# Softmax denominators of all heads as rows of one PSUM bank, contexts and Wo per 128 targets

### What is the reference?

```python
q = (ht @ Wq + bq) / sqrt(64); k = hs @ Wk + bk; v = hs @ Wv + bv   # hs, ht: layer norms, 4096 x 512
logits = where(edge_mask != 0, q k^T, -1e30)          # per head, 4096 x 4096
probs = softmax(logits); ctx = probs @ v
ht = layer_norm(ht + ctx @ Wo + bo)
out = layer_norm(x + ht + gelu(ht @ W1) @ W2)
```

### What does the change do?

The denominators of all 8 heads become rows of one PSUM bank `den_ps`: for each pair and head one product with a block of 32 columns of `ones` as weights, into 32 of the bank's partitions, pairs 0 and 1 first, pairs 2 and 3 added on top with a block whose second column is one. The inverses are taken from that bank in four pieces of 128 targets. A spread covers all four pairs of 128 targets; context, its split and Wo go by 128 targets too. `acc_ps` is copied to SBUF by ScalarE. The high and low parts of Wo are made during period 6 and no longer behind the last unit; Wo is loaded a period earlier. The guard against overflow reads a block of 128x1024 instead of 128x64.

```diff
-    for task, b in ((("D", 0), 6), (("B", 0), 0), (("B", 1), 1), (("D", 1), 6), (("B", 2), 0), (("B", 3), 1)):
-        put(task, b)
...
-    den, rden = (mem["den"][:, i] for i in range(2))
+    rden, den = (mem["rows"][:, i] for i in range(2))
+    acc_sb = mem["w12_raw1"][:, 4:6].rearrange("p f (m t) -> p (f m) t", t=T)
...
+    den_ps = s_ps[:, 1]
...
+    WO_HI = (UNITS * (LAST - 1) + 5, UNITS * (LAST - 1) + 9)
+    WO_LO = (UNITS * (LAST - 1) + 6, UNITS * (LAST - 1) + 10)
...
+    def den_row(m, h):
+
+        return 32 * (2 * (m % 2) + h) + m // 2
...
-            if p == LAST - 1:
+            if p == LAST - 2:
                 sp.wait_ge(x_lo_ok, QT * NC)
                 sp.dma_start(wo_raw[:], io["Wo"].rearrange("(k p) n -> p k n", p=P)).then_inc(late_in, 16)
...
+        for zeros in (slice(1, 2), slice(32, 33), slice(34, HD)):
+            pool.memset(ones[:, zeros], 0.0).then_inc(ident_ok, 1)
...
-            elif task[0] == "D":
-                to = den[:, pair_of(task)].rearrange("p m q h -> p (m q h)")
-                act.copy(to, result[:, 0:to.shape[1]]).then_inc(act_took, 1)
-            else:
-                act.copy(sums[:, task[1], 0], result).then_inc(act_took, 1)
...
-        def context(m):
-
-            act.wait_ge(ctx_raw_ok, m + 1)
-            act.activation(ctx[0][:, m], sums[:, m, 1], ACT.Identity, bias=bv[:, m:m + 1]).then_inc(ctx_ok, 1)
+        def copy_acc(m):
+
+            act.wait_ge(pv_ok, UNITS * LAST + QT * (m + 1))
+            if m == 0:
+                wait_filled(act, ("K", LAST, PAIRS - 1))
+            act.copy(acc_sb[:, m], acc_ps[:, m]).then_inc(acc_ok, 1)
+
+        def context(q):
+
+            act.wait_ge(ctx_raw_ok, q + 1)
+            cols = slice(q * P, (q + 1) * P)
+            for m in range(PAIRS):
+                act.activation(ctx[0][:, m, cols], sums[:, 0, q % 2, m * P:(m + 1) * P], ACT.Identity,
+                               bias=bv[:, m:m + 1]).then_inc(ctx_ok, 1)
+
+        def copy_den():
+
+            act.wait_ge(rden_ok, QT)
+            act.copy(den, den_ps).then_inc(acc_ok, 1)
...
+            if u in WO_HI:
+                out_weights_hi(WO_HI.index(u))
+
+        for m in range(PAIRS - 1):
+            copy_acc(m)
...
-        out_weights_hi(0)
-        out_weights_hi(1)
-        take(("D", 0))
+        copy_acc(PAIRS - 1)
         split(0)
-        take(("B", 0))
-        take(("B", 1))
         context(0)
-        take(("D", 1))
         context(1)
-        take(("B", 2))
-        take(("B", 3))
+        copy_den()
         context(2)
         context(3)
         split(1)
...
-        def inverse_den(task):
-            dve.wait_ge(act_took, place[task] + 1)
-            dve.reciprocal(rden[:, pair_of(task)], den[:, pair_of(task)]).then_inc(rden_ok, 1)
+        def inverse_den(q):
+            dve.wait_ge(den_ok, 1)
+            dve.reciprocal(rden[:, q * P:(q + 1) * P], den_ps[:, q * P:(q + 1) * P]).then_inc(rden_ok, 1)
...
-        def context(m):
-            dve.wait_ge(act_took, place["B", m] + 1)
-            dve.wait_ge(pv_ok, UNITS * NC)
-            dve.tensor_tensor(sums[:, m, 1], acc_ps[:, m], sums[:, m, 0], ALU.mult).then_inc(ctx_raw_ok, 1)
-
-        def context_lo(m):
-            dve.wait_ge(ctx_ok, m + 1)
-            dve.scalar_tensor_tensor(ctx[1][:, m], sums[:, m, 1], bv[:, m:m + 1], ctx[0][:, m].bitcast(F32),
-                                     ALU.add, ALU.subtract).then_inc(ctx_lo_ok, 1)
+        def context(q):
+            dve.wait_ge(spread_ok, q + 1)
+            if q == 0:
+                dve.wait_ge(acc_ok, PAIRS)
+            if q > 1:
+                dve.wait_ge(ctx_ok, PAIRS * (q - 1))
+                dve.wait_ge(ctx_lo_ok, PAIRS * (q - 1))
+            dve.tensor_tensor(sums[:, 0, q % 2].rearrange("p (m t) -> p m t", m=PAIRS), acc_sb[:, :, q * P:(q + 1) * P],
+                              w_ps[:, q % 2].rearrange("p (m t) -> p m t", m=PAIRS), ALU.mult).then_inc(ctx_raw_ok, 1)
+
+        def context_lo(q):
+            cols = slice(q * P, (q + 1) * P)
+            for m in range(PAIRS):
+                dve.wait_ge(ctx_ok, PAIRS * q + m + 1)
+                dve.scalar_tensor_tensor(ctx[1][:, m, cols], sums[:, 0, q % 2, m * P:(m + 1) * P], bv[:, m:m + 1],
+                                         ctx[0][:, m, cols].bitcast(F32), ALU.add, ALU.subtract).then_inc(ctx_lo_ok, 1)
 
         def guard():
 
-            dve.wait_ge(rden_ok, 2)
-            dve.reduce_max(worst[:, 0:1], mem["den"][:].rearrange("p i m q h -> p (i m q h)"), AX_X).then_inc(guard_ok, 1)
+            dve.wait_ge(rden_ok, QT)
+            dve.wait_ge(acc_ok, PAIRS + 1)
+            dve.reduce_max(worst[:, 0:1], mem["rows"][:, 0:2].rearrange("p i t -> p (i t)"), AX_X).then_inc(guard_ok, 1)
...
+            if u in WO_LO:
+                out_weights_lo(WO_LO.index(u))
+        inverse_den(0)
+        inverse_den(1)
         context(0)
         context(1)
         context_lo(0)
-        inverse_den(("D", 1))
         context_lo(1)
+        inverse_den(2)
+        inverse_den(3)
         context(2)
...
-        def denominators(task):
-            result = free_bank(task)
-            if task[1] == 0:
+        def denominators(half):
+
+            if half == 0:
                 pe.wait_ge(exp_ok, 2 * (len(units) - 1))
-            pairs = range(PAIRS)[pair_of(task)]
-            for i, m in enumerate(pairs):
-                pe.wait_ge(added, last_add(m))
-                for q in range(QT):
-                    for h in range(2):
-                        at = 2 * QT * i + 2 * q + h
-                        last = pe.matmul(result[:, at:at + 1], sums[:, m, h, q * P:(q + 1) * P], ones[:, 0:1], start=True, stop=True)
-            last.then_inc(filled, 1)
-
-        def spread_inverse(m):
-
-            pe.wait_ge(rden_ok, 1 if m < PAIRS - 1 else 2)
-            if m < 2:
+                pe.wait_ge(ident_ok, 12)
+            pe.wait_ge(added, last_add(2 * half + 1))
+            for m in (2 * half, 2 * half + 1):
+                for h in range(2):
+                    rows = slice(den_row(m, h) // 32 * 32, den_row(m, h) // 32 * 32 + 32)
+                    last = pe.matmul(den_ps[rows], ones[:, 32 * half:32 * half + 32], sums[:, m, h],
+                                     start=(half == 0), stop=(half == 1))
+            if half == 1:
+                last.then_inc(den_ok, 1)
+
+        def spread_inverse(q):
+
+            pe.wait_ge(rden_ok, q + 1)
+            if q < 2:
                 pe.wait_ge(exp_ok, 2 * len(units))
-            result = free_bank(("B", m))
-            for q in range(QT):
+            else:
+                pe.wait_ge(ctx_raw_ok, q - 1)
+            for m in range(PAIRS):
                 for h in range(2):
-                    last = pe.matmul(result[h * HD:(h + 1) * HD, q * P:(q + 1) * P],
-                                     rden[:, m, q, h:h + 1].broadcast_to([P, HD]), ident[:], start=True, stop=True)
-            last.then_inc(filled, 1)
+                    row = den_row(m, h)
+                    last = pe.matmul(w_ps[h * HD:(h + 1) * HD, q % 2, m * P:(m + 1) * P],
+                                     ident[:, row:row + 1].broadcast_to([P, HD]), rden[:, q * P:(q + 1) * P], start=True, stop=True)
+            last.then_inc(spread_ok, 1)
...
-            pe.wait_ge(ctx_lo_ok, m + 1)
+            pe.wait_ge(ctx_lo_ok, PAIRS * q + m + 1)
             if (m, q) == (0, 0):
                 pe.wait_ge(w_lo_ok["dve"], len(WEIGHTS) + 2)
-            if (m, q) == (0, 1):
-                pe.wait_ge(ctx_raw_ok, 2)
-            if (m, q) == (0, 2):
-                wait_taken(pe, ("D", 1))
+            if (m, q) == (0, 3):
+                pe.wait_ge(acc_ok, PAIRS + 1)
...
-        denominators(("D", 0))
+        denominators(0)
         products(len(units) - 2)
         products(len(units) - 1)
+        denominators(1)
         spread_inverse(0)
         spread_inverse(1)
-        denominators(("D", 1))
-        spread_inverse(2)
-        spread_inverse(3)
-        for m in range(PAIRS - 1):
-            for q in range(2):
-                attention_out(m, q)
-        for q in range(2):
-            attention_out(PAIRS - 1, q)
-        for q in range(2, QT):
+        for q in range(QT):
             for m in range(PAIRS):
                 attention_out(m, q)
+            if q == 0:
+                spread_inverse(2)
+                spread_inverse(3)
```

More of the change, by code:

```diff
@@ L1236, in fast_regions @@
     sb("top", [P, 4, PAIRS])
-    sb("den", [P, 2, PAIRS, QT, 2])
     sb("worst", [P, 4])
@@ L1340, in fast @@
     edge_ok, scores_ok, exp_ok, prob_ok, pv_ok, added = (sem(n) for n in ("edge_ok", "scores_ok", "exp_ok", "prob_ok", "pv_ok", "added"))
-    seed_ok = nc.alloc_semaphore("f_seed_ok")
+    seed_ok, acc_ok = (nc.alloc_semaphore("f_" + n) for n in ("seed_ok", "acc_ok"))
     top_row_ok, top_ok, top_turned, top_all, shift_ok = (sem(n) for n in ("top_row_ok", "top_ok", "top_turned", "top_all", "shift_ok"))
```

(28 more changed lines are left out.)

### What did one profiled run look like?

One profiled execution on the slowest core, in us unless ns is written; L12 is line 12 of the kernel. 1 busy time (PEld: TensorE's weight loads), 2 busy tenths in 40 slices (PEclk: granted clock), 3 DMA queues, 4 the chain that ended last, 5 costly groups with the idle time before them and its releaser, 6 DMA issues.

```text
span 593.2 us, 9337 instructions; the slowest of 8 cores (590.8 to 593.2 us)
## 1 busy us (share of the span) xinstructions
PE 557.0 (94%) x3559; PEld 375.0 (63%) x3559; DVE 458.6 (77%) x546; ACT 311.4 (52%) x382; POOL 71.4 (12%) x58
## 2 busy tenths in 40 slices
PE   4898989999999999999999999999999988999992
PEld 1666547666566566566566566666545878888871
DVE  5867687789999889998988999888889385334444
ACT  2575444666555656655666565655599323443320
POOL 2420001001001000100100000000000133434411
PEclk9998999999999999999999999999999698999997
DMA  8851254312313132330322121030080207000002
GB/s 229 266 156 60 15 149 73 109 54 72 54 56 108 4 90 54 73 92 23 102 23 70 50 25 38 0 107 1 5 281 0 72 22 263 2 0 2 0 1 75
DMA packets 35789, 42.67 MB, mean 72 GB/s; under 512 B 17347, under 2 KB 17347, under 8 KB 35738
## 3 DMA queue, kind: packets, MB, share of 16 engines
q1 hardware_dynamic: 35738, 42.01, 25.7%
HBM read 40.72 MB, written 1.11 MB: 71 GB/s over the span
## 4 chain that ended last, share of the span: by engine, by line
PE 85%; DVE 6%; ACT 4%; issue 3%; DMA 0%; ACTq 0%; POOLq 0%; POOL 0%; SPq 0%; DVEq 0%
PE f_w_ps L2253 28%; PE f_acc_ps L2319 17%; PE f_s_ps L2307 15%; PE f_acc_ps L2429 8%; PE f_acc_ps L2439 3%; PE f_w_ps L2235 3%; PE f_s_ps L2439 3%; ACT f_prob L1806 2%; PE f_s_ps L2338 2%; PE f_w_ps L2226 1%; PE f_w_ps L2307 1%; PE f_acc_ps L2274 1%; DVE f_stats L1867 1%; ACT f_v L1721 1%; PE f_acc_ps L2368 1%
## 5 line engine op out<-in xcount | busy, mean ns | idle before, releaser
L1806 ACT ACTIVATE f_prob<-f_s_ps,f_top,f_x_scale 128x1024 f32<-128x1024 f32 x121 | 146.2, 1208 | 123.4 <-PE f_s_ps L2307 103.4
L2253 PE MATMUL f_w_ps<-f_wkv,f_zt 64*128 64x512 f32 x768 | 182.1, 391 | 0.0
L2253 PE MATMUL f_w_ps<-f_zt,f_wkv 64*128 64x512 f32 x720 | 176.4, 391 | 0.0
L1981 DVE TENSOR_TENSOR f_prob<-f_prob,f_edge 128x1024 f32<-128x1024 f32 x120 | 146.7, 1223 | 36.1 <-ACT f_prob L1806 35.4
L2000 DVE TENSOR_TENSOR f_sums<-f_sums,f_prob 128x1024 f32<-128x1024 f32 x120 | 147.0, 1225 | 5.3 <-ACT f_prob L1806 0.7
L2253 PEld LDWEIGHTS f_w_ps<-f_wkv,f_zt 64*128 64x128 f32 x768 | 137.8, 186 | 10.3
L2253 PEld LDWEIGHTS f_w_ps<-f_zt,f_wkv 64*128 64x128 f32 x720 | 133.4, 186 | 16.2 <-DVE f_kst L1958 0.3
L2319 PE MATMUL f_acc_ps<-f_prob,f_v 128*64 128x512 f32 x512 | 125.7, 612 | 0.0
L2307 PE MATMUL f_s_ps<-f_q,f_kst 64*128 64x512 f32 x726 | 111.4, 408 | 6.8 <-ACT f_prob L1806 6.8
L2307 PEld LDWEIGHTS f_s_ps<-f_q,f_kst 64*128 64x128 f32 x726 | 65.6, 184 | 66.1 <-ACT f_prob L1806 29.8
L2319 PEld LDWEIGHTS f_acc_ps<-f_prob,f_v 128*64 128x64 f32 x512 | 31.3, 137 | 59.6 <-issue 54.6
(11 more groups left out here) (137 smaller groups left out, 473.9 us busy)
## 6 DMA issues: line engine op xcount, KB each, us to landing
f_xt<-in_xt SPq DMA_DIRECT2D x32, 256.0 KB, 3.8
f_adj<-in_adj_t SPq DMA_DIRECT2D x16, 512.0 KB, 4.0
f_w_raw<-in_w SPq DMA_DIRECT2D x4, 2048.0 KB, 13.6
f_z<-in_x SPq DMA_DIRECT2D x28, 256.0 KB, 2.6
f_ht<-in_h_target SPq DMA_DIRECT2D x4, 256.0 KB, 4.5
f_sums<-in_Wq SPq DMA_DIRECT2D x2, 512.0 KB, 7.3
f_v<-in_x SPq DMA_DIRECT2D x1, 1024.0 KB, 11.2
f_sums<-in_Wk SPq DMA_DIRECT2D x2, 512.0 KB, 15.1
```

The lines of the kernel that those rows point to most:

```text
L1806: act.activation(prob[:, u % PR], score_banks(u)[:], ACT.Exp, bias=top[:, 3, m:m + 1], scale=scale).then_inc(exp_ok, 2)
L1981: dve.tensor_tensor(prob[:, u % PR], prob[:, u % PR], edge[:, p % 2, j].unsqueeze(1).broadcast_to([P, 2, T]), ALU.mult).then_inc(prob_ok, 1)
L2253: last = pe.matmul(task_bank(task), x, y, start=((part, k, i) == (0, 0, 0)), stop=False)
```

### What were the times without the change?

| | |
|---|---|
| median of 3 runs | 594.75 us (594.36 to 595.1) |
| profiled execution, its own time | 595.3 us |
| span of its slowest core | 593.2 us (cores 590.8 to 593.2) |
| PE busy | 557.0 us, 94% |
| DVE busy | 458.6 us, 77% |
| ACT busy | 311.4 us, 52% |
| POOL busy | 71.4 us, 12% |
| chain that ended last | PE 85%, DVE 6%, ACT 4%, issue 3% |

### What was predicted before the run?

TensorE was taken as almost always busy, mostly on waste, after the last scores. Wo would move from 474.3 to 465.2 us, VectorE work leaving about 5.3 us of gain: 589.5 us, range 587.0 to 592.5.

### What happened to the run time?

The edit saved 0.95% of the run time.

The changed kernel takes 589.23 us (median) against 595.04 us before, a ratio of 0.9905 (95% interval 0.9889 to 0.9921): 5.8 us less. In some executions of every kernel the cores of one die show a lower granted clock and the time is longer (two of the five of the changed kernel, 629 and 642 us); only the others are compared here. The profiled execution's slowest core spans 586.9 us, against 593.2 us.

A forecast was written before the change was run, and what follows sets the result against it.

The forecast's parts named there:

- the norm: Normalisation of the first two target tiles, behind Wo: ended at 485.6 us before, should end near 480.3, about 5.3 us gained.
- 24 one-column denominator products: After the last scores: they take 7.86 us, clock falls to 0.50, context products behind take 3.68 us; most of it removed.
- Column tiles: First denominators become four 512-column products on separate column tiles; if side by side, each half takes an estimated 1.0 us.
- The way to the other side: Denominator tiles do not overlap (+5 us), gaps between spreads keep the clock low into Wo (+2 us): 596.5 us; slower 0.05.
- Start of Wo: Behind denominators, inverses and spreads: Wo at 474.3 us before, near 465.2 after; second half of denominators ends near 460.8.
- The cost for each element: VectorE reciprocal: about 6.25 ns an element, from 0.30 us for 24 and 0.20 for 8; 0.95 us per inverse of 128.
- VectorE's chain: Before the first residual, VectorE carries 3.8 us of inverses and all four tiles' split work, so Wo's lead is not all kept.
- a split of 128 targets: Context splits on VectorE: a 0.75 us operation becomes four of some 0.33 us.
- Wo in period 6: The Wo split moved to period 6 should fall into idle time of ScalarE and VectorE; no size given.
- The step that missed: Low clock tied to the one-column products; pieces of 128 targets counted as added VectorE work, 0.75 us becoming four of 0.33.

### Why was the prediction right, and the step that missed?

The time forecast was 589.5 us, and 589.23 us was measured. Part of that closeness is luck: on the core that the forecast was worked out from, the norm gained 6.6 us and not the 5.3 forecast, while the chip, whose slowest core changes, gained 5.8.

**The main cause.** The forecast put the gain on the 24 one-column denominator products, which took 7.9 us and left a clock of half speed behind. They are the main cause: with the new denominators, but with Wo's split and the order by pairs of heads as in the kernel before, the time was 592.01 us, 3.0 us less than before; with only the making of Wo's high and low parts moved into period 6 it stayed (594.56 against 594.97 us); and with the one-column products put back into the changed kernel beside the new ones it rose to 598.33 us, 9.1 us above the changed kernel. The 3.0 us belong to all that came with the new denominators, the copy of the context sums to SBUF and inverses taken straight from PSUM among it; the 9.1 us are the products' own and that of the clock that fell with them. On the core that the forecast was worked out from, the clock's share can be estimated from durations: the 24 products took 7.86 us against 5.58 on a core whose clock fell only at their end, the context products behind them 3.68 instead of 1.94, the first spreads 2.79 instead of 1.97. That is 4.8 of the 9.2 us by which Wo now starts earlier. (The forecast called these context products eight; they are four, which leave eight records.)

**Column tiles.** The forecast estimated 1.0 us for four products on 32-column tiles, if they run side by side; each half took 1.07 us. Four full-width products of the same 512 columns took 3.70 us in the run that gave TensorE unused products while it waited for the inverses, and the trace has the first records of the four tiles start within 0.02 us of one another and last 0.6 us each: the tiles did overlap, 3.5 times as fast. The way to the other side that the forecast named, tiles in turn and 596.5 us, did not come about.

The Trainium skill says, in "TensorE: Matmul & The Clock Gate", section "Why this matters for your kernels", that products whose outputs lie at PSUM partitions 32j run at the same time, three tiles 2.38 times as fast. The 1.07 against 3.70 us for four tiles agree with that.

**Start of Wo.** Forecast 465.2 us, by a second half of the denominators that ends near 460.8 and inverses of 0.95 us each. Measured 465.2 on the core of the forecast and 465.4 on the slowest, with an end at 461.1 and 461.3 and inverses of 0.89 to 0.96 us: the half ended 0.3 to 0.5 us later than forecast, and what follows it took that much less. The cost for each element, drawn from two reciprocals of 24 and 8 elements, held for 128.

The Trainium skill says, in "VectorE: DVE Perf Modes", section "First, the fixed hardware budget", that the reciprocal is an iterated divide with a repeat count of 8. The direction agrees: an inverse of 128 elements took about 0.9 us, an elementwise product of 512 on the same engine 0.69 us, so an element of the inverse took some five times as long; a factor of eight is not shown.

**VectorE's chain.** The forecast let the lead shrink on VectorE, which carries the inverses and the small splits, and the norm of the first two target tiles end near 480.3; it ended at 479.0 on the same core and at 479.3 on the slowest. Two terms were mis-sized: a split of 128 targets was taken as 0.33 us and measured 0.27 (eight in 2.19 us), so sixteen of them cost 1.0 us less, and the four inverses took 3.5 us for the 3.8 forecast. Both stand in VectorE's chain ahead of the norm, and together they are as large as the 1.3 us by which it ended early; no run isolates them.

**Wo in period 6.** It was to fall into idle time, and did: moved alone, it left the kernel's time as it was. VectorE's idle time ahead of the masks in that period, 372 to 424 us, shrank from 8.4 to 6.5 us while the split took 2.4 us; first the kernel before, then the changed one, both of core 6:

```profile
L1981 DVE TENSOR_TENSOR f_prob<-f_prob,f_edge 128x1024 f32<-128x1024 f32 x16 | 19.6, 1226 | 8.4 <-ACT f_prob L1806 8.4
```

```profile
L1993 DVE TENSOR_TENSOR f_prob<-f_prob,f_edge 128x1024 f32<-128x1024 f32 x16 | 19.6, 1224 | 6.5 <-ACT f_prob L1820 6.5
...
L2021 DVE TENSOR_TENSOR f_zt<-f_xt,f_zt 128x1024 fp32r<-128x1024 f32 x2 | 2.4, 1214 | 0.0
```

**The step that missed.** The forecast counted the order by 128 targets only as more work for VectorE, and the low clock only as an effect of the one-column products. Both were short. With all four inverses ahead of the first spread and everything behind them by pairs of heads (and Wo made in period 6) the time was 591.4 to 591.8 us: the order by 128 targets is worth 2.4 us. There TensorE waited 3.5 us for the inverses, its clock fell to 0.50, and the spreads took 6.6 us on the slowest core. With four unused products in that wait the clock stayed at 1.00, the spreads took 3.9 us and the kernel 590.15 us. So 1.2 to 1.5 of the 2.4 us are the clock (the first taken against the kernel before on each chip, the second from the times as they are), and in the changed kernel it stays up behind a wait of only 1.1 us for the first inverse. The remaining 0.9 to 1.3 us would be the earlier start of Wo, a difference between runs on two chips that no run of its own isolates.

Added up in the order in which the parts were undone, the 5.8 us are: denominators 3.0, Wo moved 0.4, order by 128 targets 2.4. In another order the shares would differ: with the new denominators alone the clock fell as well, behind a wait of 4.3 us, so the 3.0 us do not hold all that a full clock gives. The 3.0 have an interval of about 1.1 us to either side, so that they exceed the 2.4 is not shown. Products and low clock together, the 3.0 us and the 1.2 to 1.5 of the order's 2.4, are most of the gain. The 0.4 us rest on two times of one kernel and are smaller than the intervals, so they are not shown to differ from nothing.

### What carries over to other kernels?

At a seam between stages, count the small products not by their columns but by their number (at full clock a one-column product took 0.24 us, one of 512 columns 0.92 us), and look at the granted clock behind them: here, by the estimate above, about half of the 9.2 us that Wo gained was time lost to half speed. Where an output has one row, one product with a narrow block of weights on a column tile of its own, many columns long, replaces a list of one-column products (the 24 that took 7.9 us became part of two groups of 1.1 us). And order the work so that TensorE gets its first input from a serial VectorE step early: where it had to wait for all four inverses, 3.4 us together, its clock fell; where it went on after the first, of 0.96 us, it did not.

### What did the runs show of the hardware?

Before the change, the clock fell at other times on other cores of the same execution. Core 7 ran almost all of the same 24 products at full clock; it fell at 462.8 us, 0.2 us before their end (0.77 in 460 to 465 us):

```profile
457.41 5.58 PE L2338 MATMUL f_s_ps<-f_ones,f_sums 128*128 128x1 f32 x48
```

On the other cores they took 5.9 to 8.4 us, and the spans lay between 590.8 and 593.2 us. After the change the spans lie between 586.0 and 586.9 us: the chip's time is that of its slowest core, so a dip that only some cores meet counts in full. It also makes the gain depend on the core: 3.9 us on core 7, 6.5 us on core 6, in these two executions; which cores have the lowest clock changes from one execution to the next.

Before the clock fell, TensorE's rows show one-column products without a gap in the kernel before and where they were put back, and a wait of 3.5 to 4.3 us where all four inverses came first; after either, full-size products ran at half speed until it rose again. Another dip of this kind is still there: behind a wait of 2.2 to 2.3 us, the first 24 feed-forward products take 3.1 us on some cores (three of eight before the change, two after it) and 4.2 to 4.6 us on the others (granted clock 0.72 in 480 to 485 us on the slowest core of the changed kernel). The wait is the same on all of them.
